# Cross-attention and a routed expert layer on one core: key copies on ScalarE, a shorter routing list, alternating row buffers

## The edit

The key copy moves from one VectorE instruction to four ScalarE activations, one for each of the four heads of a quarter, in order behind the query copy. Of the routing list on VectorE, three conversions (the index to float, the slot to integer, the running count to bf16) are left out, and the copy of the row numbers moves to GpSimd. The two row buffers are used in turn, each with a semaphore of its own. The context for the key rotation of group g + 1 is asked for during group g, the key rotations come one place earlier in GpSimd's order, the weight loads are spread between the context loads, and the loops over the groups are unrolled.

```diff
@@ tiles
-        rowbs = [sb(n, GRP * K * ROW) for n in ("rowb", "last_rowb")]
+        rowbs = [sb(n, GRP * K * ROW) for n in ("rowb0", "rowb1")]
-        msum, macc = sb("msum", E), sb("macc", E)
-        macc_b = sb("macc_b", E, BF16)
+        msum, macc = sb("msum", E), sb("macc", E, BF16)
@@ groups_loop
-            for G in range(3):
+            for G in range(NG + 2):
                 body(G)
-            with eng.Fori(3, NG - 2) as G:
-                body(G)
-            for G in range(NG - 2, NG + 2):
-                body(G)
@@ sync
+            load_ck(1, 0)
+            load_ck(1, 1)
+            for g in range(1, NG):
+                e, n = 2 * g - 2, 2 if g < NG - 2 else 6
+                for i in range(GRP):
+                    load_ctx(GRP * g + i, i)
+                    if i == 0 and g < NG - 2:
+                        wait_apart(sp, (s["x_in"], 16 * g + 32))
+                        load_x(g + 2)
+                    if i > 1 and g < NG - 1:
+                        load_ck(g + 1, i - 2)
+                    if i > 0 and g < NG - 1:
+                        (load_mag, load_freq, load_down)[i - 1](e, n)
@@ scalar
+            def take_k(m, i):
+                act.wait_ge(s["k_turned"], m + 1)
+                wait(act, s["scores_done"], m - 1)
+                spread = kT[i % 2].rearrange("p (c j t) -> p j c t", c=CHUNKS, j=JH)
+                for j in range(JH):
+                    ins = act.activation(spread[:, j], PK.rearrange("p (c t) -> p c t", c=CHUNKS), ACT.Copy,
+                                         scale=cst[:, C_HEAD + HEAD * j:C_HEAD + HEAD * j + 1])
+                ins.then_inc(s["k_copied"], 1)
@@ copy_rows
-                rowb = rowbs[is_last(R)]
-                if not is_last(R):
-                    wait(act, s["rows_scattered"], 16 * GRP * K * R)
+                rowb = rowbs[R % 2]
+                wait(act, rows_scattered[R % 2], 16 * GRP * K * (R // 2))
@@ body of scalar
                         take_q(n + 1, (i + 1) % 4)
+                        take_k(n + 1, (i + 1) % 4)
@@ vector
-            def take_k(m, i):
-                dve.tensor_tensor(kT[i % 2].rearrange("p (c j t) -> p c j t", c=CHUNKS, j=JH),
-                                  PK.rearrange("p (c t) -> p c t", c=CHUNKS).unsqueeze(2).to_broadcast([P, CHUNKS, JH, CHUNK]),
...
-                dve.tensor_copy(ixf[:, :].rearrange("p (b k) -> p b k", k=K), mi3[:, :, 0:K]).then_inc(s["ixf_done"], 1)
...
-                dve.tensor_copy(macc_b[:, :], macc[:, :]).then_inc(s["macc_copied"], 1)
-                dve.tensor_copy(slots[is_last(R)][:, :], slf[:, :]).then_inc(s["slot_done"], 1)
-                dve.tensor_copy(rowb[:, :].rearrange("p (c w) -> p c w", w=ROW)[:, :, P].bitcast(I32),
-                                batch(rowid, R, GRP * K)).then_inc(s["row_id"], 1)
+                    dve.tensor_reduce(slots[R % 2][:, :], prod[:, :].rearrange("p (c e) -> p c e", e=E), AX.X,
+                                      ALU.add).then_inc(s["slot_done"], 1)
@@ gpsimd
-                    if i > 1 and is_in(G, 0, NG - 1):
-                        rotate_k(G + 1, i - 2)
+                    if i in (1, 3) and is_in(G, 0, NG - 1):
+                        rotate_k(G + 1, i // 2)
@@ scatter
                 if first == 0:
+                    wait(pool, rows_scattered[R % 2], 16 * GRP * K * (R // 2))
+                    pool.tensor_copy(rowbs[R % 2][:, :].rearrange("p (c w) -> p c w", w=ROW)[:, :, P].bitcast(I32),
+                                     batch(rowid, R, GRP * K)).then_inc(s["row_id"], 1)
```

More of the change, by code:

```diff
@@ L165, in build @@
         xlnT = sb("xlnT", GRP * P)
-        rowbs = [sb(n, GRP * K * ROW) for n in ("rowb", "last_rowb")]
+        rowbs = [sb(n, GRP * K * ROW) for n in ("rowb0", "rowb1")]
         lg = sb("lg", GRP * E)
         mx8, mi8 = sb("mx8", GRP * 8), sb("mi8", GRP * 8, U32)
-        ixf = sb("ixf", GRP * K)
         oh = sb("oh", GRP * K * E)
         msel = sb("msel", GRP * E, BF16)
-        posb, prod, slf = sb("posb", GRP * E), sb("prod", GRP * K * E), sb("slf", GRP * K)
-        slots = [sb(n, GRP * K, I32) for n in ("slots", "last_slots")]
-        msum, macc = sb("msum", E), sb("macc", E)
-        macc_b = sb("macc_b", E, BF16)
+        posb, prod = sb("posb", GRP * E), sb("prod", GRP * K * E)
+        slots = [sb(n, GRP * K, I32) for n in ("slots0", "slots1")]
+        msum, macc = sb("msum", E), sb("macc", E, BF16)
         v12 = sb("v12", B * K)
@@ L220, in build @@
             xln_done xln_turned xln_copied logits_done
-            lg_done max_done maxi_done ixf_done oh_done sel_done pos_done posb_done prod_done slf_done slot_done
-            row_copied row_id msum_done macc_done macc_copied rows_scattered v12_done
+            lg_done max_done maxi_done oh_done sel_done pos_done posb_done prod_done slot_done
+            row_copied row_id msum_done macc_copied v12_done
             cnt_done tab tab_ready scores_apart ratio_done eps_done fills_done pad_ready
@@ L231, in build @@
         v_in = [sem(f"v_in{i}") for i in range(GRP)]
+        rows_scattered = [sem(f"rows_scattered{i}") for i in range(2)]
         xt_in = [sem(f"xt_in{i}") for i in range(2)]
@@ L263, in groups_loop @@
         def groups_loop(eng, body):
-            for G in range(3):
+            for G in range(NG + 2):
                 body(G)
-            with eng.Fori(3, NG - 2) as G:
-                body(G)
-            for G in range(NG - 2, NG + 2):
-                body(G)
-        def is_last(R):
-            return isinstance(R, int) and R == NG - 1
         def is_in(G, lo, hi):
@@ L347, in _, with load_mag, load_freq, load_down @@
             wdn_v = wdn[:, :].rearrange("p (e c d) -> p e c d", e=E, c=2)
[L349 to L353, removed]
+            def load_mag(e, n):
+                sp.dma_start(wmf_v[:, e:e + n, 0, :], bank_mag[e:e + n].rearrange("e d h -> d e h")).then_inc(s["w_in"], 16)
+            def load_freq(e, n):
+                sp.dma_start(wmf_v[:, e:e + n, 1, :], bank_freq[e:e + n].rearrange("e d h -> d e h")).then_inc(s["freq_in"], 16)
+            def load_down(e, n):
+                sp.dma_start(wdn_v[:, e:e + n], bank_down[e:e + n].rearrange("e (c p) d -> p e c d", c=2)).then_inc(s["w_in"], 16)
             wait_apart(sp, (s["x_in"], 16))
@@ L383, in _ @@
             sp.wait_ge(s["fills_done"], 16 * (E + 1))
-            sp.wait_ge(s["rows_scattered"], 16 * GRP * K * NG)
+            for r in rows_scattered:
+                sp.wait_ge(r, 16 * GRP * K * NG // 2)
             def tiles(T, par):
@@ L499, in positions @@
                 pe.matmul(P_POS.rearrange("p (b e) -> p b e", e=E), ones_b[:, :],
-                          macc_b[:, :].unsqueeze(1).to_broadcast([P, GRP, E]), start=False, stop=True).then_inc(s["pos_done"], 1)
+                          macc[:, :].unsqueeze(1).to_broadcast([P, GRP, E]), start=False, stop=True).then_inc(s["pos_done"], 1)
             pe.wait_ge(s["rw_copied"], 1)
@@ L523, in _ @@
             pe.wait_ge(s["macc_copied"], NG + 1)
-            pe.matmul(P_CNT, ones_b[:, :], macc_b[:, :], start=True, stop=True).then_inc(s["cnt_done"], 1)
+            pe.matmul(P_CNT, ones_b[:, :], macc[:, :], start=True, stop=True).then_inc(s["cnt_done"], 1)
             pe.wait_ge(s["chosen_done"], 1)
@@ L630, in _ @@
             act.wait_ge(s["zero_ready"], ZEROED)
+            act.wait_ge(s["consts_in"], 16)
             for i in range(GRP):
@@ L633, in _ @@
             take_q(0, 0)
+            take_k(0, 0)
             def body(G):
@@ L747, in _ @@
                 dve.memset(t[:, :], 0.0).then_inc(s["zero_ready"], 1)
-            dve.memset(macc[:, :], 0.0).then_inc(s["macc_done"], 1)
-            dve.memset(macc_b[:, :], 0.0).then_inc(s["macc_copied"], 1)
+            dve.memset(macc[:, :], 0.0).then_inc(s["macc_copied"], 1)
             dve.memset(zero16[:, :], 0.0).then_inc(s["zero_ready"], 1)
@@ L799, in rotate_q @@
                 dve.tensor_tensor(qrot[h][:, :], q1[:, :], q2[:, :], ALU.add).then_inc(s["q_exp"], 1)
-            def take_k(m, i):
-                dve.wait_ge(s["k_turned"], m + 1)
-                wait(dve, s["scores_done"], m - 1)
-                dve.tensor_tensor(kT[i % 2].rearrange("p (c j t) -> p c j t", c=CHUNKS, j=JH),
-                                  PK.rearrange("p (c t) -> p c t", c=CHUNKS).unsqueeze(2).to_broadcast([P, CHUNKS, JH, CHUNK]),
-                                  cst[:, C_HEAD:C_HEAD + 32:HEAD].unsqueeze(1).unsqueeze(3).to_broadcast([P, CHUNKS, JH, CHUNK]),
-                                  ALU.mult).then_inc(s["k_copied"], 1)
             dve.memset(mv[:, :], 1.0).then_inc(s["mv_ready"], 1)
@@ L859, in choose @@
                 dve.wait_ge(s["maxi_done"], GRP * R + GRP)
-                dve.tensor_copy(ixf[:, :].rearrange("p (b k) -> p b k", k=K), mi3[:, :, 0:K]).then_inc(s["ixf_done"], 1)
                 dve.tensor_copy(batch(v12, R, GRP * K).rearrange("p (b k) -> p b k", k=K), mx3[:, :, 0:K]
```

(31 more changed lines are left out.)

## The program it belongs to

```python
def retention_forward(Q, K, V):                   # Q = layernorm(x), K = V = ctx
    q = _xpos(split(Q, HEAD), downscale=False)    # rotation of column pairs
    k = _xpos(split(K, HEAD), downscale=True)
    scores = jnp.einsum('bhsd,bhtd->bhst', q, k) * D[None]   # causal decay
    return jnp.einsum('bhst,bhtd->bhsd', scores, v)

x = x + retention_forward(_layernorm(x), ctx, ctx)
xl = _layernorm(x)
scores = jnp.einsum('btd,nd->btn', xl, router_w) + router_bias
topv, topi = jax.lax.top_k(scores, 2)
weights = jax.nn.softmax(topv, axis=-1)
hidden = jnp.tanh(mag) * jnp.cos(jax.nn.softplus(freq) + 0.1 + bank_phase)
out = jnp.einsum('tkd,tk->td', out_of_the_two_experts, weights)
x = x + out * rsqrt(mean(out * out) + EPS) * norm_w
```

## Where the time went without the edit

| | |
|---|---|
| median of three runs | 428.74 us |
| profiled execution: its own time, its span | 424.54 us, 422.7 us |
| TensorE, VectorE, ScalarE, GpSimd, share of the span | 60%, 70%, 52%, 57% |
| 90 to 115 us: TensorE, VectorE, ScalarE, GpSimd busy, of 25 us | 20.10, 21.31, 10.84, 18.35 us |
| 90 to 115 us: granted clock of TensorE | 0.77 |
| 165 to 190 us: the same four engines busy | 7.90, 8.86, 12.10, 16.79 us |
| 40 to 200 us: score masks on VectorE (one for each batch) | 26 |
| first matmul of the expert stage in the chain | 211.62 us |

### Its profile

One profiled execution on the slowest core, in us unless ns is written; L12 is line 12 of the kernel. 1 busy time (PEld: TensorE's weight loads), 2 busy tenths in 40 slices (PEclk: granted clock), 3 DMA queues, 4 the chain that ended last, 5 costly groups with the idle time before them and its releaser, 6 DMA issues.

```text
span 422.7 us, 12442 instructions
## 1 busy us (share of the span) xinstructions
PE 255.3 (60%) x4062; PEld 229.8 (54%) x4063; DVE 295.9 (70%) x774; ACT 219.1 (52%) x427; POOL 239.4 (57%) x233
## 2 busy tenths in 40 slices
PE   0587769687977595131197977898889876410000
PEld 0476658576766474120096877897878775410000
DVE  6677889788898875448027788779777968603892
ACT  1342563536263533181049879888988888203320
POOL 3333436776858584677000368667765875570892
PEclk9996996768669888555579999999999999565555
DMA  7226464646447631116457646665676470107822
GB/s 256 79 78 180 112 199 113 209 113 188 132 142 236 197 97 32 40 45 148 126 190 237 225 150 211 241 223 169 224 254 207 145 253 24 35 7 202 238 84 74
DMA packets 69722, 64.62 MB, mean 153 GB/s; under 512 B 7785, under 2 KB 53136, under 8 KB 69680
## 3 DMA queue, kind: packets, MB, share of 16 engines
q1 hardware_dynamic: 63920, 55.00, 42.8%
q0 software_dynamic: 4608, 8.54, 6.2%
q10 hardware_dynamic: 1152, 0.54, 0.6%
HBM read 31.30 MB, written 12.81 MB: 104 GB/s over the span
## 4 chain that ended last, share of the span: by engine, by line
issue 30%; DVE 23%; POOL 16%; PE 12%; ACT 7%; DMA 6%; SPq 2%; DVEq 2%; POOLq 1%; ACTq 0%
POOL routed_rows L1110 5%; DVE ca L1007 5%; PE ps L566 4%; POOL rstd L1090 3%; DMA routed_rows<-rowb,slots 3%; PE ps L557 2%; DVE ca L987 2%; DVE hb L1024 2%; DVE turn L1013 2%; POOL expert_outputs L1139 2%; DMA ca<-expert_outputs 2%; POOL k L1098 1%; SPq L392 1%; POOL k L1099 1%; POOL masked L1103 1%
## 5 line engine op out<-in xcount | busy, mean ns | idle before, releaser
L1139 POOL DMA_INDIRECT expert_outputs<-ob,oid x80 | 95.1, 1189 | 71.3 <-ACT ob L700 49.9
L557 PE MATMUL ps<-xtT,wst 128*128 128x128 f32 x640 | 80.1, 282 | 16.0 <-DVE ca L987 6.7
L557 PEld LDWEIGHTS ps<-xtT,wst 128*128 128x128 f32 x640 | 76.0, 196 | 19.1 <-issue 12.2
L1110 POOL DMA_INDIRECT routed_rows<-rowb,slots x56 | 55.5, 990 | 36.1 <-issue 25.0
L600 ACT COPY turned<-ps 32x128 f32<-32x128 f32 x128 | 32.8, 256 | 59.7 <-PE ps L437 58.0
L456 PE MATMUL ps<-turned 128*128 128x128 f32 x256 | 47.8, 345 | 8.6 <-issue 7.2
L566 PE MATMUL ps<-wdn,hb 128*128 x320 | 43.0, 292 | 14.3 <-DVE hb L1024 14.3
L566 PEld LDWEIGHTS ps<-wdn,hb 128*128 128x128 f32 x320 | 39.8, 203 | 16.7 <-issue 16.3
L456 PEld LDWEIGHTS ps<-turned 128*128 128x128 f32 x256 | 41.5, 246 | 11.5 <-issue 8.4
L987 DVE SCALAR_TENSOR_TENSOR ca<-ps,phT 128x512 f32<-128x512 f32 x40 | 27.3, 683 | 18.6 <-PE ps L557 16.8
L1090 POOL TENSOR_TENSOR rstd<-ve,halfneg 128x8 f32<-128x8 f32 x10 | 16.7, 1671 | 22.3 <-DVE ve L779 22.2
(11 more groups left out here) (126 smaller groups left out, 586.5 us busy)
## 6 DMA issues: line engine op xcount, KB each, us to landing
wst<-wmf SPq DMA_DIRECT2D x80, 256.0 KB, 2.9
turned<-in_v_blocks SPq DMA_DIRECT2D x32, 256.0 KB, 2.8
xt<-routed_rows SPq DMA_DIRECT2D x80, 66.0 KB
xa<-in_x SPq DMA_DIRECT2D x8, 256.0 KB
masked<-in_ctx SPq DMA_DIRECT2D x16, 128.0 KB, 3.2
cs<-in_ctx SPq DMA_DIRECT2D x32, 64.0 KB, 3.0
masked<-expert_outputs SPq DMA_DIRECT2D x8, 256.0 KB, 3.2
ca<-expert_outputs SPq DMA_DIRECT2D x8, 256.0 KB, 4.1
```

Source lines behind the costliest of these rows:

```text
L557: mm = pe.matmul(ps[:, 2 * q + k, (2 * i + c) * P:(2 * i + c + 1) * P], wst[p][:, w:w + P], xtT[h][:, (2 * q + i) * P:(2 * q + i + 1) * P] ...
L1110: pool.indirect_dma_start(xg, bass.IndirectOffsetOnAxis(ap=slots[is_last(R)][:, c:c + 1], axis=0), rowbs[is_last(R)][:, c * ROW:(c + 1) * ...
L1139: pool.indirect_dma_start(yg, bass.IndirectOffsetOnAxis(ap=oid[par][:, t:t + 1], axis=0), ob[:, t * P:(t + 1) * P], None, bounds_check=K * ...
```

## Measured

Slower: a run takes 0.83% more time than it did.

The changed kernel takes 431.15 us, the median of 20 runs (427.62 to 434.62), against 429.17 us (426.52 to 432.11) for the kernel before, run beside it as often. The ratio is 1.0083, with a 95% interval of 1.0043 to 1.0123: slower by 0.8%. The forecast was 407 us.

The account below looks back on a forecast made before the run. The prediction took VectorE, nearly full in mid-attention, and from about 139 us the single row buffer's chain as bounds. VectorE's relief 11 us, second buffer 8 us and earlier context 3 us summed to 22 us: 407 us, range 394 to 420 us.

Parts of the forecast that it names:

- what arrives of VectorE's gain: Attention stage: of 0.68 us a batch taken off VectorE, 0.35 us arrives, 11 us over 32 batches.
- the series between a batch's turn and its scores: ScalarE copies query and key in series there, so only part of VectorE's gain of 0.68 us a batch arrives.
- VectorE nearly full: Middle of the attention stage: VectorE busy 21.31 of 25 us, against 10.84 for ScalarE.
- The second row buffer: Removes ScalarE's 26.0 us wait for landings, 11.5 us of it in the chain; GpSimd's scatters keep part; counted 8 us.
- The earlier context: Removes some of the 13.1 us that key rotations waited, mostly in overlap; counted 3 us.
- The rival named: Serial copies on ScalarE delay every score 0.8 us, losing 26 us: about 443 us; chance 0.05 for slower by over 1%.
- Four key activations: Added to ScalarE in each batch, estimated at 1.0 to 1.9 us from query copies and 128x128 activations.

## Afterwards

### Why the prediction was wrong

**The main cause.** The key copy went into ScalarE's order ahead of an instruction that TensorE needs: once a group ScalarE copies the turned, normalised rows from which TensorE works out the routing logits. Behind the four key activations (1.14 us) this copy came late in seven of eight groups, TensorE waited 9.0 us for it instead of 2.4 us, and the next scores stood behind the logits in TensorE's order. With this one copy put ahead of the query and key copies, and the key copies still on ScalarE, the kernel took 420.73 us instead of 431.15 us, and the wait was 0.7 us. That the order costs this time is shown, and so is its converse: the kernel before with only the key copy moved to ScalarE took 435.59 us, 5.2 us longer than the runs beside it, with the same 9.0 us of waiting. The 10.4 us are more than the 8.3 us by which the wait got shorter. TensorE's granted clock in the middle 100 us was higher too, 0.84 instead of 0.63, and the copy now stands ahead of the query copy as well, which it did not in the kernel before; how the gain divides is not shown.

**The step that failed: what arrives of VectorE's gain.** The prediction took 0.68 us a batch off VectorE, allowed for the query and key copies in series, and kept 0.35 us a batch, 11 us in all. The move cost time in place of saving it: the changed kernel with the key copy put back on VectorE took 424.21 us, 6.9 us less than with it on ScalarE by the medians and 9.9 us less by the ratios to the kernel before. All the rest of the change together made that kernel 1.5% faster than the one before; the key copy took this gain away and 0.8% more. The prediction looked for the loss in the right engine and in the wrong place. It priced the series between a batch's turn and its scores. With the key copies left out altogether (later scores then use old keys) the kernel took 420.06 us, the same as with them in place and the turned rows ahead, so that series is nearly free, within some 3 us by an estimate from the waits. What it did not ask is which other instructions stand behind the new ones in ScalarE's order, and who waits for those.

**VectorE nearly full is not VectorE on the path.** Freed of the key copy, by leaving it out or by the better order on ScalarE, the kernel gains 3.5 to 5 us over the copy on VectorE, less than half of the 11 us. VectorE's busy time in the middle 100 us was 84.75 us before and 72.44 us with the turned rows ahead. The largest wait of TensorE from 40 to 200 us in that kernel is 20.6 us in eight groups for the choice of experts, at the end of a row of VectorE instructions; it was 17.3 us before. That such round trips, and not VectorE's load, limit the kernel then is what the waits suggest; no run tested it.

**The second row buffer, right in kind and too large.** The forecast was 8 us, most of the 11.5 us of landings that stood in the chain. With one buffer again the changed kernel had 10.6 us of landings in its chain and took 434.62 us, only 3.5 us more by the medians and 0.6 us by the ratios, within the spread of its four runs (428.24 to 435.42). ScalarE's wait for landed rows did vanish with two buffers, from 26.0 to 1.4 us. But the last three groups put 24 scatters of about 1.3 us each on GpSimd, issued one after the other: 35.0 us before, 34.4 us after, and 33.7 us in the kernel of 420.73 us. There the change itself took back part of what it gave: GpSimd's idle 3.50 us in front of one group are gone, but its new copy of the row numbers makes some 1.1 us in front of each. A landing that stands in the chain is not time won when the landing goes: other steps of the same round can be nearly as late.

**The earlier context: its wait is gone, its worth is not shown.** The forecast was 3 us. The wait of the key rotations, 13.1 us, has vanished. From the first to the eighth attention result 29.4 us pass before and 25.6 us after, and 26.6 us with the key copy on VectorE. But the late start moved the first result: it comes at 24.05 us before and at 29.09 us after, and the eighth comes at 53.48 us before and 54.72 us after. With the late start mended the stretch takes 27.4 us. So no time had been won by the eighth result, and the 2 to 4 us that the stretch is shorter can in part be due to later work finding its context already there; the earlier context was not run alone.

**A cost that was missed: the start.** GpSimd now copies the row numbers and waits for their load before its first instruction. Its first square root ran at 11.40 us instead of 7.32 us. With the wait put in front of the first scatter the kernel took 428.25 us, 2.9 us less by the medians, though within the spread of the runs.

**Not the forecast way of being slower, either.** The rival named was a delay of every score by 0.8 us, 443 us. The delay measured was in one place of each group, which is why the loss stayed smaller and could nearly cancel the gains. What the shorter routing list, the spread weight loads and the unrolled loops are worth was not run by itself.

### What to carry to other kernels

Before work is moved to an engine that has room, list what stands behind its new place in that engine's order, and find who waits for it: a copy that another engine needs at once goes ahead of copies that are needed one step later. A high busy share says that relief is possible, not what it is worth; follow the round trip of one period through all engines and price the relief by what of it lies there. And a wait that vanishes at a second buffer can return as a wait for the engine that issues the transfers, if that engine sets the pace.

### What the hardware showed

TensorE's granted clock (as a share of full speed) differed between near relatives of one kernel. From 60 to 160 us it was 0.78 before, 0.63 in the changed kernel, and 0.84 with the turned rows ahead. The eight score matmuls are seen at both levels in the chain after: 1.13 us at 2.4 GHz, in a stretch with a granted clock of 1.00, and 2.05 us at 1.2 GHz, in one with 0.50:

```profile
33.15 1.13 PE ps L449 x8
...
72.69 2.05 PE ps L449 x8
```

The Trainium skill says in "TensorE: Matmul & The Clock Gate" (Part 1, what's actually happening) that "the default state is throttled, and activity releases the throttle"; the direction agrees here, 1869 matmuls in that stretch at 0.63 and 2031 at 0.84. By the wait for the turned rows the order is loose: the four kernels with 8.9 to 10.0 us of it had 0.63, 0.64, 0.73 and 0.76, and the four with 0.7 to 3.2 us had 0.74, 0.78, 0.81 and 0.84. So the clock is not a function of this one wait. It also differs between executions of one kernel, and the time with it: of the 20 runs of the changed kernel the two with the lowest clock over the span, 0.78, took 432.58 and 434.62 us, and the one with the highest, 0.822, took 427.62 us, the least of all. With the turned rows ahead all four runs had 0.83. How much of the 10.4 us the clock accounts for stays open.

VectorE was slower beside GpSimd's key rotation. In the changed kernel the comparison that marks the chosen experts took 0.88, 0.88 and 0.85 us in three of eight groups and 0.28 or 0.29 us in the others. In the first two of the three the rotation, now one place earlier in GpSimd's order, ran beside it; in the third the rotation is shown to start 0.63 us after the comparison did, by when a fast one is over, so the spans shown do not explain that one. In the kernel before and in the one with the turned rows ahead the comparison never ran beside a rotation, and took 0.28 to 0.35 us each time. First VectorE and GpSimd in a slow group, then VectorE in a fast one, where GpSimd was issuing scatters (start, length, engine, what):

```profile
127.07 0.88 DVE L857 TENSOR_TENSOR oh<-cst,mi 128x128 f32<-128x128 f32 x1
127.98 0.63 DVE L861 TENSOR_TENSOR msel<-oh 128x64 bf16<-128x64 f32 x1
...
127.05 0.74 POOL L1083 TENSOR_TENSOR k<-masked,cst 128x256 f32<-128x256 f32 x1
127.73 0.80 POOL L1084 TENSOR_TENSOR k<-masked,cst 128x256 f32<-128x256 f32 x1
```

```profile
168.52 0.28 DVE L857 TENSOR_TENSOR oh<-cst,mi 128x128 f32<-128x128 f32 x1
168.84 0.22 DVE L861 TENSOR_TENSOR msel<-oh 128x64 bf16<-128x64 f32 x1
```

The Trainium skill, "GPSIMD Engine Reference" (Specifications), has the two engines share SBUF interfaces, with contention for VectorE instructions that read two SBUF inputs; both of these do, and the trace agrees in two of the three slow groups, at about three times the duration.

Four key activations of 128x128 took 1.14 us in a row, though each is shown with 0.37 us: their spans overlap. The forecast had estimated 1.0 to 1.9 us for them.

```profile
138.81 1.14 ACT L602 ACTIVATE turned<-ps,cst 128x128 f32<-128x128 f32 x4
```
